# One slot per pair of heads in a float32 attention block: the order of the products on TensorE

## The chip, the core and the metric

The kernel runs on one core of a Trainium2 chip. The metric is the time of one execution on the device, in microseconds (us). TensorE (PE in the profile; PEld is its loading of weights) multiplies and writes into PSUM, eight banks of 128 x 512 float32 numbers. VectorE (DVE), ScalarE (ACT) and GpSimd (POOL) do the rest; the first two read PSUM, POOL works in SBUF alone. The engines run in parallel, each through its own list of instructions in order, and wait for one another by semaphores.

## What is computed

A transformer block on x of shape (8, 512, 128): eight rows of 512 tokens. The reference, cut to what matters:

```python
h = _layernorm(x, axis=-1) * (1 + ca) + sa
q = einsum('bpm,hmd->bphd', h, Q_w) + Q_b      # 16 heads of 64; k and v alike
logits = einsum('bqhd,bkhd->bhqk', q, k) / 8
scores = softmax(where(causal, -1e5, logits))
attn = einsum('bhqk,bkhd->bqhd', scores, v)
x = x + ga * (einsum('bqhd,hdm->bqm', attn, O_w) + O_b)
h = _layernorm(x, axis=-1) * (1 + cb) + sb
x = x + gb * ffn(h)                            # 4 rounds of a top-2 mixture of 4 experts
```

## The kernel before

The kernel has two stages: attention over the eight rows, then the experts (not touched). In attention a row has 8 **pairs** of heads. TensorE's work for a pair is of these kinds, and the letters are used from here on:

- **S**, scores: four tiles of 128 queries, tile i against (i+1)·128 keys, both heads at once, one on each half of the array's rows (L492, `scores`). Banks 2 and 3 before.
- **T**, transposes: ten 128 x 128 blocks of probabilities per head, in chunks 0, 1, 2 of 4, 3 and 3 blocks (L523, `turn`). Banks 4 and 5 in turn.
- **I**, items: q and k of a later pair, and one v tile, each three passes 512 wide of split numbers (L451 to L453, `item`). Banks 0 and 1 in turn.
- **V**, values: eight products, both heads at once, one on each half of the array's columns, widths 512, 384, 256, 128 (L507, `values`). Bank 6.
- **P**, the pair's share of the output projection, three passes as an item (`project`). Bank 7.

The other engines serve each pair: DVE takes the minima of each score tile and its masked, scaled copy into `neg_s` (L858, `minima`), copies chunks 1 and 2 of the transposes (L865), adds the bias to k (L842) and inverts the sums (L872); ACT takes eight exponentials (L723), copies chunk 0 (L735), q, v and the values (L701, L706, L729); POOL scales the probabilities by the inverted sums (L1129) and splits the values for P (L1136, L1138).

A row is walked in 16 **steps**, two per pair. The order inside a step is written out by hand in `ORDER`, per engine and for even and odd steps; `ITEMS` says which items stand in which step, `AT` where the work of a row as a whole stands (gate, residual, layer norms, their transposes). An even step takes score tiles 0 and 3 of one pair, an odd step tiles 1 and 2 of the next (`TILE_ORDER`). Values of pair p are computed in two parts, over the two steps of the next pair, and projected one pair later. Rows 1 to 6 are a loop on every engine; rows 0 and 7 and the run-in (steps 6 to 15 of a row -1) are written out around it.

The waits that matter: a score tile waits until the tile before it in the same banks is reduced (`dve_min`); the first chunk of transposes waits for POOL's scaling (`pool_prob`); P waits for POOL's split (`pool_alo`).

Of the kernel before, what the change touches and what calls it, by code (L numbers as in the profile page):

```python
# [22 lines left out]
def adaln_block(nc, ins, out):  # L23
# [30 lines left out]
        [("k", 2, 0), ("v", 3, 0)],  # L54
        [("q", 3, 0)],
        [("k", 3, 0)],
        [("q", 4, 0), ("v", 4, 0)],
        [("k", 4, 0)],
        [("q", 5, 0), ("v", 5, 0)],
        [("k", 5, 0)],  # L60
        [("q", 6, 0), ("v", 6, 0)],
        [("k", 6, 0), ("v", 7, 0)],
        [("q", 7, 0), ("h2", 0, -1)],
        [("k", 7, 0), ("h", 0, 1)],
        [("q", 0, 1)],
        [("k", 0, 1), ("v", 0, 1)],
        [("q", 1, 1), ("v", 1, 1)],
        [("k", 1, 1)],
        [("q", 2, 1), ("v", 2, 1)],
# [3 lines left out]

    ORDER = {
        "pe": (
            [("scores", 0), ("turn", 0), ("turn", 1), ("items", 0), ("scores", 1), ("turn", 2), ("items", 1),
             ("values", 0), ("project", 0)],
            [("scores", 0), ("turn", 0), ("turn", 1), ("items", 0), ("turn", 2), ("scores", 1), ("items", 1),
             ("values", 0)],
        ),  # L80
        "act": (
            [("turn", 0), ("scores", 0), ("items", 0), ("items", 1), ("scores", 1)],
            [("turn", 0), ("scores", 0), ("scores", 1), ("items", 0), ("values", 0), ("items", 1)],
        ),
        "dve": (
            [("scores", 0), ("turn", 1), ("items", 0), ("inverse", 0), ("scores", 1), ("items", 1), ("turn", 2)],
            [("scores", 0), ("turn", 1), ("items", 0), ("inverse", 0), ("scores", 1), ("items", 1), ("turn", 2)],
        ),
# [3 lines left out]
    ACT_ITEMS = ("q", "v")  # L92
    TILE_ORDER = ((0, 3), (1, 2))


    AT = {
        "project6": 0, "project7": 2, "gate": 3, "add": 4, "moments2": 4,
        "root2": 7, "normal2": 7, "moments1": 6, "root1": 7, "normal1": 8,
    }

    FLAT = [(step, item) for step in range(H) for item in ITEMS[step]]
    assert len(FLAT) % 2 == 0
    H_STEP = next(step for step, item in FLAT if item[0] == "h")

# [4 lines left out]
    with ExitStack() as whole:  # L109
# [142 lines left out]
        def bank_of(n):  # L252
            return ps[n % 2]

        def bank_free(eng, n, b):

            back = n - 2
            while True:
                step, (kind, index, rel) = FLAT[back % len(FLAT)]
                row = b + rel + (back // len(FLAT))  # L260
                if there(row):
                    break
                back -= 2
                if back < -2 * len(FLAT):
                    return
            after(eng, act_item[kind] if kind in ACT_ITEMS else dve_item[kind], nth(kind, index, row))

        first = {}
        for n, (step, item) in enumerate(FLAT):
            first.setdefault(step, n)  # L270

        def items(b, u):
            return [(first[u] + i, kind, index, b + rel)
                    for i, (kind, index, rel) in enumerate(ITEMS[u]) if there(b + rel)]

        def scored(b, u):

            pair = u // 2 + 1 + u % 2
            return (b, pair) if pair < PAIRS else (b + 1, pair - PAIRS)

        def scored_before(b, u):

            return scored(b, u - 1) if u else scored(b - 1, H - 1)

        def tile_count(b, pair, i, h):

            half = 0 if i in TILE_ORDER[1] else 1
            return ((b * PAIRS + pair) * 2 + half) * 4 + TILE_ORDER[1 - half].index(i) * 2 + h

        def half_count(b, pair, u):  # L290

            return (b * PAIRS + pair) * 2 + 1 - u % 2

        def weighted(b, u):

            return (b, u // 2 - 1) if u >= 2 else (b - 1, PAIRS - 1)
# [152 lines left out]
        def _(pe):  # L449
# [11 lines left out]
            for j in range(6):  # L461
                last = nc.tensor.matmul(ps[3][:, j * B:(j + 1) * B], wmod_raw[:, j * D:(j + 1) * D], siluT, start=True, stop=True)
            last.then_inc(su_pe, 1)

            def item(b, n, kind, index, row):
                bank_free(pe, n, b)
                bank = bank_of(n)
# [13 lines left out]
                if kind in ("h", "h2"):  # L481
                    turn_normal(kind, row, bank)

            def scores(b, pair, i):
                if i == TILE_ORDER[1][0]:
                    for kind in ("q", "k"):
                        after(pe, act_item[kind] if kind in ACT_ITEMS else dve_item[kind], nth(kind, pair, b))
                after(pe, dve_min, tile_count(b, pair, i, 0))
                tok, keys = slice(i * P, (i + 1) * P), slice(0, (i + 1) * P)
                for h in range(2):  # L490
                    half = slice(DH * h, DH * (h + 1))
                    nc.tensor.matmul(ps[2 + h][:, keys], q_sb[pair % 2][half, tok], k_sb[pair % 2][half, keys],  # L492
                                     start=True, stop=True).then_inc(pe_s, 1)

            def values(b, pair, part):
                if part == 0:
                    if pair % (PAIRS // 2) == 0:
                        after(pe, act_item["v"], nth("v", TILES * (pair * 2 // PAIRS) + TILES - 1, b))
                    after(pe, act_pt, (b * PAIRS + pair) * 2 + 2)
                    after(pe, act_att, b * PAIRS + pair)  # L500
                else:
                    after(pe, dve_pt, (b * PAIRS + pair) * 4 + 4)
                for j in ((0,) if part == 0 else (1, 2, 3)):
                    for h in range(2):
                        head = pair * 2 + h
                        v = slice(head % (H // 2) * DH, (head % (H // 2) + 1) * DH)
                        last = nc.tensor.matmul(ps[6][h * DH:(h + 1) * DH, j * P:S], v_sb[head * 2 // H][:, j, v],  # L507
                                                pt[head % 4][:, PT_OFF[j]:PT_OFF[j] + S - j * P],
                                                start=(j == 0), stop=(j == 3))
                if part == 1:  # L510
                    last.then_inc(pe_pv, 1)

            def turn(b, u, c):
                if c == 0:
                    after(pe, pool_prob, (b * PAIRS + u // 2) * 2 + 2)
                if c == 2:
                    after(pe, act_pt, b * H + u + 1)
                else:
                    after(pe, dve_pt, (b * H + u) * 2 + c - 1)
                bank = ps[4 + (u * 3 + c) % 2]  # L520
                for z, (i, j) in enumerate(CHUNKS[c][0]):
                    col = P_OFF[i] + j * P
                    last = nc.tensor.transpose(bank[:, z * P:(z + 1) * P], prob[:, u % 4, col:col + P], ident[:, :])  # L523
# [27 lines left out]
            def step(b, u):  # L551
                if u == AT["add"] and there(b - 1):
                    turn_gated(b - 1)
                todo = items(b, u)
                for part, i in ORDER["pe"][u % 2]:
                    if part == "scores" and there(scored(b, u)[0]):
                        scores(*scored(b, u), TILE_ORDER[u % 2][i])
                    if part == "turn" and there(b):
                        turn(b, u, i)
                    if part == "values" and there(weighted(b, u)[0]):  # L560
                        values(*weighted(b, u), u % 2)
                    if part == "items":
                        for what in (todo[1:] if i else todo[:1]):
                            item(b, *what)
                    if part == "project":
                        if u == AT["project6"] and there(b - 1):
                            project(b - 1, PAIRS - 2)
                        if u == AT["project7"] and there(b - 1):
                            project(b - 1, PAIRS - 1)
                        if u >= 4 and u % 2 == 0 and there(b):  # L570
                            project(b, (u - 4) // 2)


            for u in range(6, H_STEP + 1):
                step(-1, u)
            pe.wait_ge(ld_bias, 16 * 6)
            nc.tensor.transpose(ps[2][:, 0:NROWS], rows, ident[0:NROWS, 0:NROWS]).then_inc(su_pe, 1)
            for u in range(H_STEP + 1, H):
                step(-1, u)
            for u in range(H):  # L580
                step(0, u)
            with pe.Fori(1, B - 1) as b:
                for u in range(H):
                    step(b, u)
            for u in range(H):
                step(B - 1, u)
# [664 lines left out]
```

## Time and profile before

| | us |
|---|---|
| median of 3 runs | 1540.72 (1540.67 to 1541.1) |
| the profiled execution | 1541.04 |
| its span, first to last instruction | 1539.3 |
| TensorE busy | 1495.2 |
| ScalarE busy | 1073.7 |
| VectorE busy | 1024.4 |
| GpSimd busy | 648.4 |

Busy time is the union of an engine's instructions. A matmul's recorded end is modelled, and matmuls overlap; so the time that a piece of TensorE's work takes is read from its start to the start of the next piece. The expert stage fills the span from about 761 us on.

### The profile page before, as it was taken

The numbers are of one execution on the slowest core, as the hardware profiler recorded it, in microseconds if no ns is written. First come the engines' busy times: TensorE is split into PE (matmuls) and PEld (weight loads), VectorE is DVE, ScalarE is ACT, GpSimd is POOL, SyncE is SP. The second block draws the span as 40 slices with busy tenths as digits, with TensorE's granted clock in tenths as the row PEclk, the third lists the DMA queues.
The fourth block names the chain that finished last, engine by engine and source line by source line (L and its number), as shares of the span: only waits on it lengthen the run. The fifth ranks groups of instructions, "written<-read, shape, count | busy, mean of one in ns | idle before, by whom it ended". The sixth has DMA issues, their size and how long they took to land.

```text
span 1539.3 us, 28200 instructions
## 1 busy us (share of the span) xinstructions
PE 1495.2 (97%) x7694; PEld 1036.4 (67%) x7694; DVE 1024.4 (67%) x2737; ACT 1073.7 (70%) x2460; POOL 648.4 (42%) x875
## 2 busy tenths in 40 slices
PE   6999999999999999999899999999999999999998
PEld 3555555555555555555478887878878788788886
DVE  4666757666675766766567676666766667767665
ACT  4666666666666666666567877878778787787775
POOL 3554555555555655655523323223232232232332
PEclk9999999999999999999999999999999999999999
DMA  7000000000000000000011111101111011110111
GB/s 175 2 1 1 2 1 0 1 0 0 1 0 1 0 0 1 0 1 1 1 50 34 55 45 46 63 28 55 52 38 62 28 55 55 35 62 32 51 56 42
DMA packets 35623, 43.64 MB, mean 28 GB/s; under 512 B 11285, under 2 KB 16970, under 8 KB 35530
## 3 DMA queue, kind: packets, MB, share of 16 engines
q1 hardware_dynamic: 35386, 42.28, 8.6%
q14 instruction: 69, 0.57, 0.1%
q8 instruction: 24, 0.39, 0.1%
q10 hardware_dynamic: 144, 0.39, 0.1%
HBM read 40.31 MB, written 2.36 MB: 28 GB/s over the span
## 4 chain that ended last, share of the span: by engine, by line
PE 83%; issue 7%; POOL 2%; DVE 2%; ACT 2%; DVEq 0%; POOLq 0%; ACTq 0%
PE bank L492 12%; PE bank L523 10%; PE bank L507 10%; PE bank L636 6%; PE bank L612 6%; PE bank L638 6%; PE bank L637 6%; PE bank L614 6%; PE bank L613 6%; PE bank L451 5%; PE bank L453 4%; PE bank L452 4%; POOL cur L1188 2%; PE bank L597 1%; PE bank L622 1%
## 5 line engine op out<-in xcount | busy, mean ns | idle before, releaser
L1015 DVE TENSOR_TENSOR hid_lo<-bank,hid_hi 128x512 fp32r<-128x512 f32 x512 | 340.8, 688 | 223.9 <-ACT hid_hi L780 215.4
L775 ACT ACTIVATE bank<-bank,biasT 128x512 f32<-128x512 f32 x512 | 340.0, 664 | 169.4 <-PE bank L614 166.9
L1188 POOL TENSOR_TENSOR cur<-cur,share 128x512 f32<-128x512 f32 x128 | 165.0, 1289 | 519.4 <-DVE share L1023 519.2
L723 ACT ACTIVATE prob<-neg_s,negmax 128x256 f32<-128x256 f32 (+3 forms) x512 | 284.0, 558 | 137.4 <-DVE negmax L858 137.3
L858 DVE CUSTOM_DVE_ANT_0 neg_s<-bank,mask 128x256 f32<-128x256 f32 (+3 forms) x512 | 238.2, 490 | 212.8 <-PE bank L492 142.5
L1129 POOL TENSOR_SCALAR prob<-prob,rinv 128x256 f32<-128x256 f32 (+3 forms) x512 | 262.8, 532 | 180.9 <-DVE rinv L872 179.2
L780 ACT CAST hid_hi<-bank 128x512 fp32r<-128x512 f32 x512 | 290.9, 602 | 0.0
L492 PE MATMUL bank<-k_sb,q_sb 64*128 64x256 f32 (+3 forms) x1024 | 209.0, 485 | 6.9 <-DVE negmax L858 6.6
L612 PE MATMUL bank<-cur_hi,w_hi 128*128 128x512 f32 x512 | 204.7, 400 | 9.5 <-DVE hid_lo L1015 7.7
L636 PE MATMUL bank<-hid_hi,w_hi 128*128 128x512 f32 x512 | 204.4, 399 | 1.3 <-DVE share L1023 1.3
L613 PE MATMUL bank<-cur_lo,w_hi 128*128 128x512 f32 x512 | 201.0, 393 | 0.0
L614 PE MATMUL bank<-cur_hi,w_lo 128*128 128x512 f32 x512 | 200.9, 392 | 0.0
L638 PE MATMUL bank<-hid_hi,w_lo 128*128 128x512 f32 x512 | 200.8, 392 | 0.0
L637 PE MATMUL bank<-hid_lo,w_hi 128*128 128x512 f32 x512 | 200.5, 392 | 0.0
L523 PEld LDWEIGHTS bank<-ident,prob 128*128 128x128 f32 x1280 | 140.2, 140 | 88.0 <-issue 55.9
L523 PE MATMUL bank<-ident,prob 128*128 128x128 f32 x1280 | 192.3, 281 | 2.1 <-ACT pt L735 1.4
L507 PE MATMUL bank<-pt,v_sb 128*64 128x512 f32 (+3 forms) x1024 | 166.1, 445 | 0.9 <-ACT att L729 0.9
L865 DVE COPY pt<-bank 128x384 f32<-128x384 f32 x256 | 142.0, 555 | 24.1 <-PE bank L523 20.9
L492 PEld LDWEIGHTS bank<-k_sb,q_sb 64*128 64x128 f32 x1024 | 77.6, 185 | 79.0 <-issue 66.7
L735 ACT COPY pt<-bank 128x512 f32<-128x512 f32 x128 | 75.0, 586 | 68.5 <-PE bank L523 68.5
L612 PEld LDWEIGHTS bank<-cur_hi,w_hi 128*128 128x128 f32 x512 | 96.9, 189 | 30.7 <-DVE hid_lo L1015 5.5
L638 PEld LDWEIGHTS bank<-hid_hi,w_lo 128*128 128x128 f32 x512 | 96.9, 189 | 21.3
(125 smaller groups left out, 1947.7 us busy)
## 6 DMA issues: line engine op xcount, KB each, us to landing
cwb<-expert_weights SPq DMA_DIRECT2D x128, 256.0 KB, 3.7
out_x<-x_sb SPq DMA_DIRECT2D x8, 256.0 KB, 2.3
w_raw<-in_L_ffn_W SPq DMA_DIRECT2D x1, 1024.0 KB, 13.4
prob<-in_L_attn_Q_w SPq DMA_DIRECT2D x1, 512.0 KB, 5.7
prob<-in_L_attn_K_w SPq DMA_DIRECT2D x1, 512.0 KB, 7.4
prob<-in_L_attn_V_w SPq DMA_DIRECT2D x1, 512.0 KB, 4.4
prob<-in_L_attn_O_w SPq DMA_DIRECT2D x1, 512.0 KB, 5.9
expert_weights<-cwT SPq DMA_DIRECT2D x32, 8.0 KB
```

The costliest lines, as they stand in the source:

```text
L492: nc.tensor.matmul(ps[2 + h][:, keys], q_sb[pair % 2][half, tok], k_sb[pair % 2][half, keys], start=True, stop=True).then_inc(pe_s, 1)
L507: last = nc.tensor.matmul(ps[6][h * DH:(h + 1) * DH, j * P:S], v_sb[head * 2 // H][:, j, v], pt[head % 4][:, PT_OFF[j]:PT_OFF[j] + S - j * P],
L523: last = nc.tensor.transpose(bank[:, z * P:(z + 1) * P], prob[:, u % 4, col:col + P], ident[:, :])
L612: nc.tensor.matmul(ps[c][:, :], w1_hi[:, e, w], cur_hi[k][:, :], start=True, stop=False)
L613: nc.tensor.matmul(ps[c][:, :], w1_hi[:, e, w], cur_lo[k][:, :], start=False, stop=False)
L614: nc.tensor.matmul(ps[c][:, :], w1_lo[:, e, w], cur_hi[k][:, :], start=False, stop=True).then_inc(pe_hid, 1)
L636: last = nc.tensor.matmul(y[:, :], w2_hi[:, e, c, :], hid_hi[n % 2][:, c, :], start=(c == 0), stop=False)
L637: last = nc.tensor.matmul(y[:, :], w2_hi[:, e, c, :], hid_lo[n % 2][:, c, :], start=False, stop=False)
L638: last = nc.tensor.matmul(y[:, :], w2_lo[:, e, c, :], hid_hi[n % 2][:, c, :], start=False, stop=(c == FC - 1))
L775: nc.scalar.activation(ps[c][:, :], ps[c][:, :], ACT.Gelu_apprx_tanh, bias=biasT[:, b1:b1 + 1]).then_inc(act_hid, 1)
L780: nc.scalar.copy(hid_hi[n % 2][:, c, :], ps[c][:, :]).then_inc(act_hi, 1)
L1015: nc.vector.tensor_tensor(hid_lo[n % 2][:, c, :], ps[c][:, :], hid_hi[n % 2][:, c, :].bitcast(F32), ALU.subtract).then_inc(dve_lo, 1)
```

## The change

A row is walked in 8 **slots**, one per pair, and each engine has one order for all. In slot s TensorE takes tiles 1 and 2 of the scores of pair s+1, the three chunks of the first head of pair s, tiles 0 and 3 of the scores, the three chunks of the second head, all items of the slot, P of pair s-2, and at the slot's end V of pair s-1 whole. Banks: score tiles 0 and 1 use banks 0 and 1, tiles 2 and 3 banks 2 and 3, and the items use these banks too (q 0, k 1, v 2 or 3); chunks 0, 1, 2 have banks 4, 5, 6; V shares bank 4 with chunk 0. So V now also waits for ACT's copy of chunk 0 of the second head, and an item for the minima of the tile that last used its bank (`bank_read`). The two layer norms' moments stand together at the start of DVE's slot 3, both normalisations in slot 4. The counts of products and of the other engines' operations per row stay. The run-in has one slot of scores before the first transposes, where it had two and a half steps.

```diff
     ITEMS = [
-        [("k", 2, 0), ("v", 3, 0)],
-        [("q", 3, 0)],
...
+        [("q", 2, 0), ("k", 2, 0), ("v", 3, 0)],
...
+        [("q", 6, 0), ("k", 6, 0), ("v", 7, 0)],
+        [("q", 7, 0), ("k", 7, 0)],
+        [("q", 0, 1), ("k", 0, 1), ("v", 0, 1), ("v", 1, 1)],
+        [("q", 1, 1), ("k", 1, 1), ("v", 2, 1)],
     ]
     ORDER = {
...
+        "pe": [("scores", 1), ("scores", 2), ("turn", 0), ("turn", 1), ("turn", 2), ("scores", 0), ("scores", 3),
+               ("turn", 3), ("turn", 4), ("turn", 5), ("items", 0), ("project", 0), ("rows", 0), ("values", 0)],
+        "act": [("scores", 1), ("turn", 0), ("scores", 2), ("scores", 0), ("scores", 3), ("turn", 3), ("items", 0),
+                ("values", 0)],
+        "dve": [("rows", 0), ("scores", 1), ("scores", 2), ("turn", 1), ("turn", 2), ("scores", 0), ("scores", 3),
+                ("turn", 4), ("inverse", 0), ("rows", 1), ("turn", 5), ("items", 0), ("rows", 2), ("inverse", 1)],
+        "pool": [("rows", 0), ("split", 0), ("inverse", 0), ("inverse", 1)],
     }
...
+                if i in (0, 3):
+                    after(pe, dve_min, tile_count(row, pair, i, 0) - 2)
...
+                if there(b):
+                    after(pe, act_pt, b * H + 2 * s + 2)
                 else:
-                    after(pe, dve_pt, (b * PAIRS + pair) * 4 + 4)
-                for j in ((0,) if part == 0 else (1, 2, 3)):
+                    after(pe, act_att, row * PAIRS + pair)
+                after(pe, dve_pt, (row * PAIRS + pair) * 4 + 4)
+                for j in range(TILES):
```

TensorE, the middle of a pair of row 0 before. L523 is T, L492 S, L451 to L453 an item (`wv_hi`: the v tile), L507 V:

```order
L523 MATMUL bank<-ident,prob 128x128 x3
L492 MATMUL bank<-k_sb,q_sb 128x384 x2
L451 MATMUL bank<-wv_hi,h_hi 128x512
L452 MATMUL bank<-wv_lo,h_hi 128x512
L453 MATMUL bank<-wv_hi,h_lo 128x512
L507 MATMUL bank<-pt,v_sb 64x384 x2
L507 MATMUL bank<-pt,v_sb 64x256 x2
L507 MATMUL bank<-pt,v_sb 64x128 x2
L492 MATMUL bank<-k_sb,q_sb 128x128 x2
L523 MATMUL bank<-ident,prob 128x128 x7
```

TensorE, a slot of row 0 in the changed kernel, from its first score tile (L458 is S, L489 T, L403 to L405 an item):

```order
L458 MATMUL bank<-k_sb,q_sb 128x256 x2
L458 MATMUL bank<-k_sb,q_sb 128x384 x2
L489 MATMUL bank<-ident,prob 128x128 x10
L458 MATMUL bank<-k_sb,q_sb 128x128 x2
L458 MATMUL bank<-k_sb,q_sb 128x512 x2
L489 MATMUL bank<-ident,prob 128x128 x10
L403 MATMUL bank<-h_hi,wq_hi 128x512
L404 MATMUL bank<-h_lo,wq_hi 128x512
L405 MATMUL bank<-h_hi,wq_lo 128x512
```

The same slot's end and the next one's start (L474 is V; the three rows ahead are P):

```order
L403 MATMUL bank<-att_hi,wo_hi 128x512
L404 MATMUL bank<-att_lo,wo_hi 128x512
L405 MATMUL bank<-att_hi,wo_lo 128x512
L474 MATMUL bank<-pt,v_sb 64x512 x2
L474 MATMUL bank<-pt,v_sb 64x384 x2
L474 MATMUL bank<-pt,v_sb 64x256 x2
L474 MATMUL bank<-pt,v_sb 64x128 x2
L458 MATMUL bank<-k_sb,q_sb 128x256 x2
```

Score tiles stand two and two, transposes ten and ten, the items in one run that P continues, and V in one piece.

ScalarE, the last two steps of row 0 before, up to the loop's branch:

```order
L735 COPY pt<-bank 128x512
L723 ACTIVATE prob,sums<-neg_s,negmax 128x128 x2
L723 ACTIVATE prob,sums<-neg_s,negmax 128x512 x2
L735 COPY pt<-bank 128x512
L723 ACTIVATE prob,sums<-neg_s,negmax 128x256 x2
L723 ACTIVATE prob,sums<-neg_s,negmax 128x384 x2
L701 ACTIVATE q_sb<-bank,biasT 128x512
L729 ACTIVATE att<-bank,biasT 128x512
L706 COPY v_sb<-bank 128x512
```

ScalarE, the last slot of row 0 in the changed kernel:

```order
L682 ACTIVATE prob,sums<-neg_s,negmax 128x256 x2
L693 COPY pt<-bank 128x512
L682 ACTIVATE prob,sums<-neg_s,negmax 128x384 x2
L682 ACTIVATE prob,sums<-neg_s,negmax 128x128 x2
L682 ACTIVATE prob,sums<-neg_s,negmax 128x512 x2
L693 COPY pt<-bank 128x512
L664 ACTIVATE q_sb<-bank,biasT 128x512
L669 COPY v_sb<-bank 128x512
L688 ACTIVATE att<-bank,biasT 128x512
```

The copy of chunk 0 of the second head (the second `pt`) now stands behind all eight exponentials, and the copy of the values is the last of the slot.

## Rows read from the trace of the kernel before

**Rows 1.** The page, part 1: busy us, share of the span, instructions.
```profile
PE 1495.2 (97%) x7694; PEld 1036.4 (67%) x7694; DVE 1024.4 (67%) x2737; ACT 1073.7 (70%) x2460; POOL 648.4 (42%) x875
```
**Rows 2.** Windows (us, each engine's busy us, clock, DMA): a row; the attention's end.
```profile
212.80:304.60 91.80, 91.22 (x526) 51.23 (x524) 61.14 (x214) 58.94 (x170) 51.17 (x83) 1.00 0.00 1
...
740.00:762.00 22.00, 16.94 (x105) 9.21 (x102) 6.25 (x17) 8.17 (x20) 10.94 (x16) 1.00 0.01 1
```
**Rows 3.** Timeline of PE (start us, busy us, what, count): one pair.
```profile
339.32 0.49 PE L492 MATMUL bank<-k_sb,q_sb 64*128 64x128 f32 x4
339.75 0.98 PE L523 MATMUL bank<-ident,prob 128*128 128x128 f32 x7
340.49 0.48 PE L451 MATMUL bank<-h_hi,wk_hi 128*128 128x512 f32 x1
...
341.36 1.13 PE L492 MATMUL bank<-k_sb,q_sb 64*128 64x512 f32 x4
342.42 0.55 PE L523 MATMUL bank<-ident,prob 128*128 128x128 f32 x3
342.90 1.08 PE L507 MATMUL bank<-pt,v_sb 128*64 128x512 f32 x4
343.91 0.50 PE L451 MATMUL bank<-att_hi,wo_hi 128*128 128x512 f32 x1
...
344.80 0.70 PE L492 MATMUL bank<-k_sb,q_sb 64*128 64x256 f32 x4
345.44 0.98 PE L523 MATMUL bank<-ident,prob 128*128 128x128 f32 x7
346.17 0.48 PE L451 MATMUL bank<-h_hi,wq_hi 128*128 128x512 f32 x1
346.49 0.39 PE L452 MATMUL bank<-h_lo,wq_hi 128*128 128x512 f32 x1
346.72 0.40 PE L453 MATMUL bank<-h_hi,wq_lo 128*128 128x512 f32 x1
346.95 0.49 PE L523 MATMUL bank<-ident,prob 128*128 128x128 f32 x3
347.37 0.92 PE L492 MATMUL bank<-k_sb,q_sb 64*128 64x384 f32 x4
348.22 0.50 PE L451 MATMUL bank<-wv_hi,h_hi 128*128 128x512 f32 x1
...
349.13 1.51 PE L507 MATMUL bank<-pt,v_sb 128*64 128x384 f32 x12
350.57 0.49 PE L492 MATMUL bank<-k_sb,q_sb 64*128 64x128 f32 x4
```
**Rows 4.** Chain that ended last (start us, us, what): the loop's turn, two rows.
```profile
212.25 2.01 issue
...
304.08 1.95 issue
```
**Rows 5.** The page, part 5: groups of minima and exponentials, with mean ns of one.
```profile
L723 ACT ACTIVATE prob<-neg_s,negmax 128x256 f32<-128x256 f32 (+3 forms) x512 | 284.0, 558 | 137.4 <-DVE negmax L858 137.3
L858 DVE CUSTOM_DVE_ANT_0 neg_s<-bank,mask 128x256 f32<-128x256 f32 (+3 forms) x512 | 238.2, 490 | 212.8 <-PE bank L492 142.5
```
**Rows 6.** Timeline of DVE and POOL in the pair of rows 3.
```profile
348.47 0.56 DVE L858 CUSTOM_DVE_ANT_0 neg_s<-bank,mask 128x384 f32<-128x384 f32 x1 [0.88 <-PE bank L492]
...
348.95 0.55 DVE L858 CUSTOM_DVE_ANT_0 neg_s<-bank,mask 128x384 f32<-128x384 f32 x1
...
347.89 2.05 POOL L1129 TENSOR_SCALAR prob<-prob,rinv 128x128 f32<-128x128 f32 x4 [0.78 <-DVE rinv L872]
```
**Rows 7.** Timeline of PE, the end of attention.
```profile
755.31 1.08 PE L507 MATMUL bank<-pt,v_sb 128*64 128x512 f32 x4 [0.88 <-ACT att L729]
757.38 0.50 PE L451 MATMUL bank<-att_hi,wo_hi 128*128 128x512 f32 x1 [0.99 <-POOL att_lo L1138]
...
761.17 1.03 PE L597 MATMUL bank<-wg_sb,cur 128*128 128x4 f32 x8 [1.39 <-ACT cur L798]
```

More of the change, by code:

```diff
@@ L70, in adaln_block @@
     ]
     ORDER = {
[L75 to L84, printed above, removed]
@@ L250, in nth, with items, bank_of, scored @@
             return b * per_row + index + 1
[L252 to L283, printed above, removed]
-        def tile_count(b, pair, i, h):
[L287 to L296, printed above, removed]
+        def items(b, s):
+            return [(kind, index, b + rel) for kind, index, rel in ITEMS[s] if there(b + rel)]
+        def bank_of(kind, index):
+            return {"q": 0, "k": 1, "v": 3 if index == 1 else 2, "h": 3, "h2": 3}[kind]
+        def scored(b, s):
+            return (b, s + 1) if s + 1 < PAIRS else (b + 1, 0)
+        def weighted(b, s):
+            return (b, s - 1) if s else (b - 1, PAIRS - 1)
+        def projected(b, s):
+            return (b, s - 2) if s >= 2 else (b - 1, PAIRS + s - 2)
+        def tile_count(b, pair, i, h):
+            return (b * PAIRS + pair) * 8 + TILE_ORDER.index(i) * 2 + h
         ROWS = 2
@@ L461, in _, with bank_read, item @@
             for j in range(6):
-                last = nc.tensor.matmul(ps[3][:, j * B:(j + 1) * B], wmod_raw[:, j * D:(j + 1) * D], siluT, start=True, stop=True)
+                last = nc.tensor.matmul(ps[5][:, j * B:(j + 1) * B], wmod_raw[:, j * D:(j + 1) * D], siluT, start=True, stop=True)
             last.then_inc(su_pe, 1)
-            def item(b, n, kind, index, row):
-                bank_free(pe, n, b)
-                bank = bank_of(n)
+            def bank_read(bank, b, s):
+                row, pair = scored(b, s)
+                if there(row):
+                    after(pe, dve_min, tile_count(row, pair, 0 if bank < 2 else 3, bank % 2) + 1)
+            def item(b, s, kind, index, row):
+                bank_read(bank_of(kind, index), b, s)
+                bank = ps[bank_of(kind, index)]
                 if kind in ("q", "k", "v") and index == 0 and isinstance(row, int) and row == 0:
@@ L480, in item, with scores @@
                     three(bank[:, :], h_hi[:, tok], h_lo[:, tok], w_hi["wv"][:, cols], w_lo["wv"][:, cols]).then_inc(pe_item[kind], 1)
[L481 to L488, printed above, removed]
+            def scores(b, s, i):
+                row, pair = scored(b, s)
+                if i == 1:
+                    after(pe, act_item["q"], nth("q", pair, row))
+                    after(pe, dve_item["k"], nth("k", pair, row))
+                if i == 2:
+                    late = [index + rel * 2 * TILES for kind, index, rel in ITEMS[s - 1] if kind == "v"]
+                    if late:
+                        after(pe, act_item["v"], nth("v", late[-1], b - 1 if s == 0 else b))
+                    if s == 5:
+                        after(pe, dve_item["h2"], b)
+                    if s == 6 and there(b + 1):
+                        after(pe, dve_item["h"], b + 2)
+                if i in (0, 3):
+                    after(pe, dve_min, tile_count(row, pair, i, 0) - 2)
                 tok, keys = slice(i * P, (i + 1) * P), slice(0, (i + 1) * P)
@@ L574, in _, with step @@
-            for u in range(6, H_STEP + 1):
-                step(-1, u)
-            pe.wait_ge(ld_bias, 16 * 6)
[L577 to L581, printed above, removed]
+            def step(b, s):
+                for part, i in ORDER["pe"]:
+                    if part == "scores" and there(scored(b, s)[0]):
+                        scores(b, s, i)
+                    if part == "turn" and there(b):
+                        turn(b, 2 * s + i // 3, i % 3)
+                        if s == 2 and i == 2 and there(b - 1):
+                            turn_gated(b - 1)
+                    if part == "values" and there(weighted(b, s)[0]):
+                        values(b, s)
+                    if part == "items":
+                        for what in items(b, s):
+                            item(b, s, *what)
+                    if part == "project" and there(projected(b, s)[0]):
+                        project(*projected(b, s))
+                    if part == "rows" and s == 4 and there(b - 1):
+                        bank_read(3, b, s)
+                        turn_normal("h2", b - 1, ps[3])
+                    if part == "rows" and s == 5 and there(b + 1):
+                        bank_read(3, b, s)
+                        turn_normal("h", b + 1, ps[3])
@@ L582, in _ @@
+            step(-1, 5)
+            pe.wait_ge(ld_bias, 16 * 6)
+            nc.tensor.transpose(ps[4][:, 0:NROWS], rows, ident[0:NROWS, 0:NROWS]).then_inc(su_pe, 1)
+            for s in (6, 7):
+                step(-1, s)
+            for s in range(PAIRS):
+                step(0, s)
             with pe.Fori(1, B - 1) as b:
[L583 to L586, printed above, removed]
+                for s in range(PAIRS):
+                    step(b, s)
@@ L587, in _ @@
+            for s in range(PAIRS):
+                step(B - 1, s)
             step(B, 0)
-            step(B, 1)
             def gate(k, r, q):
@@ L716, in exps @@
                     after(act, dve_min, tile_count(b, pair, i, h) + 1)
-                    if first and h == 1:
-                        row, late = (b, pair - 2) if pair >= 2 else (b - 1, pair + PAIRS - 2)
-                        if there(row):
-                            after(act, pe_t, (row * H + 2 * late + 1) * 3 + n + 2)
-                    if isinstance(b, int) and b == 0 and pair < 2 and i == TILE_ORDER[1][0]:
+                    if isinstance(b, int) and b == 0 and pair < 2 and i == TILE_ORDER[0]:
                         act.wait_ge(dve_wlo if pair == 0 else pool_wlo, h + 1)
-                    nc.scalar.activation(prob[:, head % 4, w], neg_s[n][:, h, 0:(i + 1) * P], ACT.Exp, scale=-1.0,
+                    nc.scalar.activation(prob[:, head % 4, w], neg_s[i // 2][:, h, 0:(i + 1) * P], ACT.Exp, scale=-1.0,
                                          bias=negmax[:, h, i:i + 1], accum_out=sums[:, head % 4, i:i + 1]).then_inc(act_exp, 1)
@@ L728, in attended, with turned, step @@
                 after(act, pool_alo, b * PAIRS + pair - 1)
-                nc.scalar.activation(att[pair % 2][:, :], ps[6][:, :], ACT.Identity,
+                nc.scalar.activation(att[pair % 2][:, :], ps[4][:, :], ACT.Identity,
                                      bias=biasT[:, VB + pair:VB + pair + 1]).then_inc(act_att, 1)
-            def turned(b, u, c):
-                after(act, pe_t, (b * H + u) * 3 + c + 1)
-                dst, width = CHUNKS[c][1], len(CHUNKS[c][0]) * P
-                nc.scalar.copy(pt[u % 4][:, dst:dst + width],
-                               ps[4 + (u * 3 + c) % 2][:, 0:width]).then_inc(act_pt, 1)
-            def step(b, u):
-                todo = items(b, u)
-                for part, i in ORDER["act"][u % 2]:
-                    if part == "scores" and there(scored(b, u)[0]):
-                        exps(*scored(b, u), TILE_ORDER[u % 2][i])
+            def turned(b, u):
+                after(act, pe_t, (b * H + u) * 3 + 1)
+                nc.scalar.copy(pt[u % 4][:, 0:S], ps[4][:, :]).then_inc(act_pt, 1)
+            def step(b, s):
+                for part, i in ORDER["act"]:
+                    if part == "scores" and there(scored(b, s)[0]):
+                        exps(*scored(b, s), i)
+                        if s == H_SLOT and i == TILE_ORDER[0] and there(b + 1):
+                            normed(b + 1)
                     if part == "turn" and there(b):
-                        turned(b, u, i)
-                    if part == "values" and u % 2 == 1 and there(weighted(b, u)[0]):
-                        attended(*weighted(b, u))
+                        turned(b, 2 * s + i // 3)
+                    if part == "values" and there(weighted(b, s)[0]):
+                        attended(*weighted(b, s))
                     if part == "items":
-                        for what in (todo[1:] if i else todo[:1]):
-                            item(b, *what)
-            for u in range(6, H_STEP + 1):
-                step(-1, u)
+                        for what in items(b, s):
+                            item(*what)
+            normed(0)
             split("wv")
@@ L907, in modulate2, with rows_ @@
                                         modT[:, 3, bass.ds(row, 1)], ALU.mult, ALU.add).then_inc(dve_item["h2"], 1)
[L909 to L910 removed]
+            def rows_(b, s, i):
+                if (s, i) == (2, 0) and there(b - 1):
                     gate_attention(b - 1)
[L912 to L913 removed]
+                if (s, i) == (2, 1) and there(b - 1):
                     add_attention(b - 1)
[L915 to L925 removed]
+                if (s, i) == (3, 0) and there(b - 1):
@@ L932, in step @@
-                if u == AT["normal1"] and there(b + 1):
+                if (s, i) == (4, 1) and there(b + 1):
                     normalise(b + 1, norm1, mv1, rstd1, pool_rstd1, dve_norm1)
+                if (s, i) == (4, 2) and there(b - 1):
+                    modulate2(b - 1, ps[3])
+                if (s, i) == (5, 2) and there(b + 1):
+                    modulate1(b + 1)
+            def step(b, s):
+                for part, i in ORDER["dve"]:
+                    if part == "scores" and there(scored(b, s)[0]):
+                        minima(*scored(b, s), i)
+                    if part == "turn" and there(b):
+                        turned(b, 2 * s + i // 3, i % 3)
+                    if part == "inverse" and there(scored(b, s)[0]):
+                        inverse(*scored(b, s), i)
+                    if part == "items":
+                        for kind, index, row in items(b, s):
+                            if kind == "k":
+                                key(index, row)
+                    if part == "rows":
+                        rows_(b, s, i)
@@ L955, in _ @@
             dve.wait_ge(su_dve, 6)
-            for u in range(AT["normal1"] + 1, H_STEP + 1):
-                step(-1, u)
+            rows_(-1, 5, 2)
             for n, name in enumerate(("wq", "wk")):
@@ L1126, in normalise @@
                     head = (2 * pair + h) % 4
[L1127 removed]
+                    for i in TILE_ORDER[2 * n:2 * n + 2]:
                         w = slice(P_OFF[i], P_OFF[i + 1])
```

256 lines of the change are left out of this document (93 added, 163 removed), and 3 rows, old and new, of the table ITEMS.

## The prediction

> **What bounds the kernel now.** I read the page's busy times first: TensorE is busy for 97% of the span, no other engine for more than 70% [rows 1]. A busy TensorE can still be a badly used one, so the next view is the windows: in one row of attention (91.8 us) TensorE is idle for 0.58 us, at the full clock, while DVE, ACT and POOL work 61, 59 and 51 us [rows 2]. So TensorE's own list sets the pace, and only what makes that list shorter, or a new wait in it, counts. The timeline of TensorE over one pair shows where the time of the list goes [rows 3]: take each piece from its start to the next one's start. The pair lasts from 339.32 to 350.57, 11.25 us, and the pieces change kind 14 times. The chain that ended last has a hole of 2 us once a row, where DVE turns its loop; from the end of one hole to the end of the next is 306.03 - 214.26 = 91.77 us, the time of a row [rows 4].
>
> **What a change of kind costs.** All from [rows 3]. Transposes: seven after S are busy 0.98, three 0.55, so one is 0.108. Three between I and S take 0.42, that is 0.10 more than 3 x 0.108: leaving T for S costs 0.10. Three between S and V take 0.48: entering from S costs another 0.06. Seven between S and I take 0.74, as 7 x 0.108 would (0.76); what the next item loses there (its first pass 0.32, where the second takes 0.23) is within the same 0.1, so between T and I a change is almost free. An item between T and T takes 0.78, before S or V about 0.1 more, after S 0.91. Scores take 0.43, 0.64, 0.85, 1.06 for widths 128 to 512: 0.21 for each 128 columns and 0.22 besides. By that 0.21, V of width 512 should take 0.85 and takes 1.01; V of 384, 256 and 128 together should take 1.28 and take 1.44: each piece of V pays 0.16 for entering and leaving.
>
> **The sum for a slot.** Before: S 2.97, T 0.74 + 0.48 + 0.73 + 0.42 = 2.37, items 0.87 + 0.78 + 0.91 = 2.56, P 0.89, V 1.01 + 1.44 = 2.45; together 11.24. After, with the same products:
> S 2.97 (as now: two tiles in a row are taken to cost no more than the tile does beside other kinds).
> T: ten between S and S 0.48 + 7 x 0.108 = 1.24, ten between S and I 0.74 + 3 x 0.108 = 1.06; together 2.30.
> Items and P are one run of twelve passes: 0.78 + 9 x 0.23 + 0.10 for the step to V = 2.95, against 3.45.
> V in one piece: 2.45 - 0.16 = 2.29.
> Together 10.51: 0.73 less per slot, with 6 changes of kind. A row also has 12 transposes of its own (1.3 us): 8 x 10.51 + 1.3 = 85.4 us, against 91.77. Part of the difference is the idle 0.58 of [rows 2], which followed DVE's hole; in the new order that hole falls where DVE has nothing to do (below).
>
> **The one price that no row shows** is that of a score tile straight after a score tile, and of V on V where the width changes. From both sides: nothing, as taken, since a tile's two passes, with different weights, follow each other within these numbers; or as much as leaving T costs, 0.10, twice a slot, and 0.16 that V doesn't save. I take nothing, since the nearest row is a run of equal passes (items, 0.23 each, whatever weights they load); the other end makes 0.36 x 64 = 23 us. The Trainium skill, TensorEngine Tiling (Array Packing), Key Properties, says that changing the tiling mode, not just the tile, drains the array. S (half the rows) and V (half the columns) are such modes and T and I share one, which agrees with T to I being almost free; by it two tiles of S in a row cost nothing, and the sum stands; were the 0.10 a price of new weights and banks, the time would be the 23 us longer.
>
> **New waits, walked through one slot** (us from its first score, by the pieces above): tiles 1 and 2 at 0 and 0.64, T 1.49, tiles 0 and 3 at 2.73 and 3.15, T 4.21, items 5.28, P 7.4, V 8.2, end 10.5.
> Tile 3 waits for both minima of tile 2. Before, from the start of that tile on TensorE (347.37 [rows 3]) to the end of its second minimum (348.95 + 0.55 [rows 6]) took 2.13. In the slot tile 3 comes 0.85 + 1.24 + 0.43 = 2.52 after tile 2: 0.4 to spare, the tightest place.
> V waits for ACT's copy of chunk 0 of the second head, behind all exponentials. Tile 3's minima end about 2.6 after its start (2.13, and 0.21 and 0.26 for the width; estimate), so at 5.8; two exponentials of some 0.7 (0.56 is the mean over widths [rows 5]) bring 6.6, the copy 7.2. V comes at 8.2: 1.0 to spare.
> The next slot's first T, at 10.5 + 1.5 = 12.0, waits for POOL's scaling. DVE has the minima (8 x 0.49 = 3.9 [rows 5]), four copies of 0.5, k at 7.0 when its product is done; the second inversion stands behind k at 7.8; POOL's two scalings of 2.05 [rows 6] start at 6.4, so they end at 10.5: 1.5 to spare. In slot 4 the two normalisations push k and both behind it by 2.8 us (with the modulation): scaling ends at 12.5 of a slot that is 11.0 long, where T is due at 12.45. So 0.1 to 0.3 us a row is lost there.
> Values are copied from 10.6 to 11.3, T needs bank 4 at 12.0. P waits for POOL's split, which starts when the values are copied (0.8 of the slot) and takes 1.9: 2.7, needed at 7.4. Items wait for the minima of tiles 0 and 3, done by 4.4 and 5.8, needed at 5.3 and 6.7 (h 0 of tile 3, 5.2).
> Moments of both norms (3.3 us) stand at the start of DVE's slot 3. DVE ends slot 2 at 8.7 and the first minimum of slot 3 is due at 11.9: they fit, with 0.1 to 0.3 us of delay that tile 3's spare 0.4 takes up. DVE's 2 us hole at the loop's turn [rows 4] falls in the same sort of gap (7.8 to 11.4); that cover is gone if DVE's slot grows by 1.5 us.
>
> **The ends.** In the run-out V and P depend on each other. Before, V of a pair ended at 755.31 - 0.88 = 754.43 and P of that pair came at 757.38, 2.95 later, with another V in between [rows 7]. Now P of pair 6 stands ahead of V of pair 7 and nothing is between: TensorE waits about 2.9 us. Slots 6 and 7 have no items to cover ACT's copy and POOL's scaling: about 1 us each. In exchange those rows lose changes of kind too. The run-in has less before the first transposes; the work isn't gone, only waits between. I put that at 0 to 5 us of gain, 3 taken. Ends together: 3 - 4 = about -1.
>
> **The sum.** Per row 91.77 - 85.4 - 0.3 = 6.0. Eight rows 48, ends -1: 47 us. Profiled execution 1541.04 - 47 = 1494. Its distance to the median is 0.3, so 1494 for the median too. The expert stage is untouched.
>
> **Rivals.**
> Forecast: junctions go, the waits stay covered. 1486 to 1501. Chance 0.68. For it: [rows 2], idle 0.6%, and equal pieces that last the same in every pair.
> Same kinds side by side don't save (the other end above): 1494 + 23 = 1517, with part of it 1505. Chance 0.12.
> Waits take the place: the minima of tile 2 or POOL's scaling end late. For it: 0.4 us is little, and a slot 0.73 shorter gives every other engine less time; against: DVE, ACT and POOL have 7.6, 7.4 and 6.4 us of work in 10.5. At 0.1 to 0.6 us a slot, 1500 to 1532. Chance 0.13.
> Better than forecast (run-in, or less than 0.22 besides the columns for a second tile): 1478 to 1486. Chance 0.02.
> Slower than before: V behind ACT's copy. It costs nothing up to 1.0 us of lateness and the whole gain at 1.0 + 0.73; from there each 0.1 us is 6 us, so a copy 2.2 us late makes 1541 + 0.47 x 64 = 1571. The copy stands behind eight exponentials that each wait for a minimum, so DVE's lateness reaches it. Against: ACT would have to lose 2 us in a slot in which it has 3 spare. Chance 0.03.
> The clock: were transposes side by side too little work to hold the clock at 2.4 GHz, TensorE would fall to 1.2. A tenth of attention's 713 us at half speed is up to 71 us more: 1565. Against: from 740 to 762 us transposes and values alone, with 5 us of 22 idle, ran at clock 1.00 [rows 2]. Chance 0.02. The Trainium skill, TensorE: Matmul & The Clock Gate, Part 4, says that transposes don't count as busy for the clock in the same way; that window does not bear it out for this mix.
> That the change doesn't do what it says is excluded: the lists above show the order.
>
> **How the numbers follow.** 1494 is the likeliest case. The range 1484 to 1517 holds the forecast (0.68), most of the second case and half of the third. Faster by over 0.2% (below 1537.6; less than 0.2% is what a measurement here can't tell from none): 0.68 + 0.12 + 0.13 + 0.02 less a little for waits that eat everything = 0.94. Slower 0.05, same 0.01.
>
> **What would show it.** A slot on TensorE of 10.5 us, a row of 85.7, attention's end near 714 instead of 761.17 [rows 7]; the second tile of S 0.21 x width / 128 + 0.22 after its start; items every 0.23 through P; V 2.29. Wrong: idle of TensorE before tile 3 with DVE named, before T with POOL named, before V with ACT named, or a clock under 1.00.

## The result, and the profile after

The changed kernel takes 1477.23 us (median of 4 runs, 1474.64 to 1479.4) against 1540.91: a ratio of 0.9583, interval 0.9564 to 0.9601. That is 64 us less. The prediction had 47 less (1494), and 1477 lies below its range (1484 to 1517): right in direction and kind, too small in size.

The page of the changed kernel, part 1, answers to [rows 1]:

```profile
PE 1425.1 (97%) x7694; PEld 1059.2 (72%) x7694; DVE 1008.6 (68%) x2737; ACT 1069.9 (73%) x2460; POOL 650.2 (44%) x875
```

TensorE does the same 7694 products in 70 us less of busy time. The windows (us, busy us of PE, PEld, DVE, ACT, POOL, clock, DMA) show one row, as in [rows 2]:

```profile
240.00:323.70 83.70, 82.51 (x525) 54.19 (x525) 59.37 (x216) 58.45 (x170) 51.31 (x83) 1.00 0.00 0
```

A row takes 83.70 us, not 91.77, and not the 85.7 of the prediction; TensorE is idle for 1.19 us of it. The timeline of TensorE over one slot answers to [rows 3]. L458 is S, L489 T, L403 to L405 items and P, L474 V:

```profile
286.96 1.35 PE L458 MATMUL bank<-k_sb,q_sb 64*128 64x256 f32 x8
288.24 1.31 PE L489 MATMUL bank<-ident,prob 128*128 128x128 f32 x10
289.48 1.38 PE L458 MATMUL bank<-k_sb,q_sb 64*128 64x128 f32 x8
290.79 1.31 PE L489 MATMUL bank<-ident,prob 128*128 128x128 f32 x10
291.86 0.48 PE L403 MATMUL bank<-h_hi,wq_hi 128*128 128x512 f32 x1
292.18 0.39 PE L404 MATMUL bank<-h_lo,wq_hi 128*128 128x512 f32 x1
292.41 0.40 PE L405 MATMUL bank<-h_hi,wq_lo 128*128 128x512 f32 x1
292.64 0.39 PE L403 MATMUL bank<-h_hi,wk_hi 128*128 128x512 f32 x1
...
294.48 0.40 PE L405 MATMUL bank<-att_hi,wo_lo 128*128 128x512 f32 x1
294.80 2.38 PE L474 MATMUL bank<-pt,v_sb 128*64 128x512 f32 x16
297.11 1.35 PE L458 MATMUL bank<-k_sb,q_sb 64*128 64x256 f32 x8
```

From start to next start, against the prediction's sum:

| piece | before | predicted | measured |
|---|---|---|---|
| S, tiles 1 and 2 | 0.64 + 0.85 | 1.49 | 1.28 |
| S, tiles 0 and 3 | 0.43 + 1.06 | 1.49 | 1.31 |
| T, two tens | 2.37 | 2.30 | 1.24 + 1.07 = 2.31 |
| items and P | 3.45 | 2.95 | 2.94 |
| V | 2.45 | 2.29 | 2.31 |
| slot | 11.25 | 10.51 | 10.15 |

Every piece lands within 0.02 us but the scores: two tiles in a row take 0.2 less than two tiles apart. That is the whole of what was missed in an ordinary slot.

The waits of TensorE (what, waited for: us in total, times, longest):

```profile
PE bank L489 <- POOL prob L1086: 11.2, 9, 1.5
...
PE bank L403 <- POOL att_lo L1095: 3.0, 1, 3.0
...
PE bank L458 <- ACT q_sb L664: 1.0, 2, 0.8
PE bank L474 <- ACT pt L693: 1.0, 1, 1.0
...
PE bank L458 <- DVE negmax L810: 0.7, 1, 0.7
```

In rows 1 to 6 one wait is left, before the first transposes of slot 5, 1.18 to 1.21 us each time. DVE and POOL in slot 4 show where it comes from (timeline, columns as in [rows 6]):

```profile
323.71 3.01 DVE L841 TENSOR_SCALAR norm<-x_sb,mv,rstd 128x128 f32 x8
326.64 0.54 DVE L817 COPY pt<-bank 128x384 f32<-128x384 f32 x1
327.11 0.73 DVE L795 TENSOR_SCALAR k_sb<-bank,biasT 128x512 f32<-128x512 f32 x1
327.77 0.80 DVE L857 TENSOR_SCALAR cur_all<-bank,modT 128x512 f32 x1
328.49 0.16 DVE L823 RECIPROCAL rinv<-sums 128x4 f32<-128x4 f32 x1
```
```profile
328.85 2.06 POOL L1086 TENSOR_SCALAR prob<-prob,rinv 128x128 f32<-128x128 f32 x4 [2.72 <-DVE rinv L823]
```

Eight normalisations hold DVE for 2.93 us (323.71 to 326.64), the second inversion stands behind them, and POOL's scaling ends at 330.9, when the transposes start (330.97).

The end of attention on TensorE, as in [rows 7]:

```profile
686.27 2.38 PE L474 MATMUL bank<-pt,v_sb 128*64 128x512 f32 x16
691.60 0.75 PE L403 MATMUL bank<-att_hi,wo_hi 128*128 128x512 f32 x1 [2.95 <-POOL att_lo L1095]
...
693.13 3.33 PE L474 MATMUL bank<-pt,v_sb 128*64 128x512 f32 x16
697.85 1.23 PE L561 MATMUL bank<-wg_sb,cur 128*128 128x4 f32 x8 [1.39 <-ACT cur L754]
```

Attention ends at 697.85 instead of 761.17: the 63 us are all in this stage. P of pair 6 and V of pair 7 run slowly here, V in 3.33 us where it takes 2.38 elsewhere. The window over the two shows the clock with it; its clock column, the last but two, is TensorE's granted clock as a share of 2.4 GHz:

```profile
691.60:696.46 4.86, 4.86 (x19) 2.12 (x19) 0.00 (x0) 0.00 (x0) 0.00 (x0) 0.65 0.00 0
```

TensorE had been idle for 2.95 us before them, and the clock, 1.00 until then, fell to 0.53 in 691.60 to 693.10. That makes the two pieces about 1.5 us longer.

### The profile page after: what moved, and what is told of

The parts are those of the page before. It is cut to its first block, busy times and chain, and to the rows that moved or that the text cites. A ratio compares the mean times of both kernels' runs of the same rounds, so it can differ in the third digit from the quotient of the medians.

```text
span 1475.7 us, 28082 instructions
## 1 busy us (share of the span) xinstructions
PE 1425.1 (97%) x7694; PEld 1059.2 (72%) x7694; DVE 1008.6 (68%) x2737; ACT 1069.9 (73%) x2460; POOL 650.2 (44%) x875
## 4 chain that ended last, share of the span: by engine, by line
PE 80%; issue 8%; DVE 4%; POOL 4%; ACT 2%; SPq 0%; DMA 0%; DVEq 0%; POOLq 0%; ACTq 0%
PE bank L489 10%; PE bank L458 10%; PE bank L474 9%; PE bank L600 7%; PE bank L576 6%; PE bank L577 6%; PE bank L602 6%; PE bank L578 6%; PE bank L601 6%; PE bank L403 4%; PE bank L405 4%; PE bank L404 3%; POOL cur L1150 2%; POOL prob L1086 1%; PE bank L561 1%
## 5 line engine op out<-in xcount | busy, mean ns | idle before, releaser
L810 DVE CUSTOM_DVE_ANT_0 neg_s<-bank,mask 128x256 f32<-128x256 f32 (+3 forms) x512 | 231.3, 488 | 172.2 <-PE bank L458 134.5
L489 PEld LDWEIGHTS bank<-ident,prob 128*128 128x128 f32 x1280 | 138.6, 142 | 94.6 <-issue 63.8
L489 PE MATMUL bank<-ident,prob 128*128 128x128 f32 x1280 | 169.1, 279 | 11.2 <-POOL prob L1086 11.2
L458 PE MATMUL bank<-k_sb,q_sb 64*128 64x256 f32 (+3 forms) x1024 | 175.1, 460 | 1.9 <-ACT q_sb L664 1.0
L688 ACT ACTIVATE att<-bank,biasT 128x512 f32<-128x512 f32 x64 | 44.0, 687 | 161.5 <-PE bank L474 161.5
L474 PE MATMUL bank<-pt,v_sb 128*64 128x512 f32 (+3 forms) x1024 | 152.9, 441 | 1.0 <-ACT pt L693 1.0
L817 DVE COPY pt<-bank 128x384 f32<-128x384 f32 x256 | 134.6, 547 | 14.1 <-PE bank L489 14.0
L474 PEld LDWEIGHTS bank<-pt,v_sb 128*64 128x64 f32 x1024 | 68.1, 137 | 91.1 <-issue 80.4
L600 PEld LDWEIGHTS bank<-hid_hi,w_hi 128*128 128x128 f32 x512 | 96.7, 189 | 21.1 <-DVE share L980 1.7
```

What stands on the lines that cost most here:

```text
L458: nc.tensor.matmul(ps[2 * (i // 2) + h][:, keys], q_sb[pair % 2][half, tok], k_sb[pair % 2][half, keys], start=True, stop=True).then_inc(p ...
L474: last = nc.tensor.matmul(ps[4][h * DH:(h + 1) * DH, j * P:S], v_sb[head * 2 // H][:, j, v], pt[head % 4][:, PT_OFF[j]:PT_OFF[j] + S - j * P],
L489: last = nc.tensor.transpose(ps[4 + c][:, z * P:(z + 1) * P], prob[:, u % 4, col:col + P], ident[:, :])
L600: last = nc.tensor.matmul(y[:, :], w2_hi[:, e, c, :], hid_hi[n % 2][:, c, :], start=(c == 0), stop=False)
```

## Experiments

Two theories of the 0.22 us that a score tile takes beside its columns. TILE, the prediction's: each tile pays it. RUN: a run of tiles pays it once, for entering and leaving. Each kernel below is the changed kernel with the edit shown. The kernel before took 1541.56 and 1541.59 us beside these runs, against 1540.91 above, so the times can be set against 1477.23.

### A run of scores pulled apart

```diff
-  "pe": [..., ("scores", 0), ("scores", 3), ("turn", 3), ("turn", 4), ...
+  "pe": [..., ("scores", 0), ("turn", 3), ("scores", 3), ("turn", 4), ...
```

> The changed kernel with the second pair of score tiles pulled apart on TensorE: tile 0, the first chunk of the second head's transposes, tile 3 (64 slots, one more piece of S and of T in each). Theory RUN: the 0.22 us that a score tile takes beside its columns is paid once for a run of tiles, on entering and leaving; so pulling one run apart costs 0.2 more, and 0.16 for leaving and entering the transposes: 0.36 a slot, 23 us, less 3 to 5 us of the wait on POOL in slot 5 that a longer slot shortens: 1495 to 1498 against 1477.5, and tiles 0 and 3 take 0.43 and 1.06. Theory TILE (the prediction's): the 0.22 belongs to every tile wherever it stands, and only the 0.16 is paid: 10 us less the same relief, 1483 to 1486. In both, tile 3's first pass may wait 0.05 for the copy of chunk 0.

Measured: 1507.39 us (ratio 0.9775, 0.9753 to 0.9798), 30 more than the changed kernel. TensorE's timeline, the middle of a slot 6 (with work of the row on ACT):

```profile
269.17 1.31 PE L489 MATMUL bank<-ident,prob 128*128 128x128 f32 x10
270.42 0.49 PE L458 MATMUL bank<-k_sb,q_sb 64*128 64x128 f32 x4
271.39 0.66 PE L489 MATMUL bank<-ident,prob 128*128 128x128 f32 x4 [0.48 <-ACT pt L693]
271.97 1.13 PE L458 MATMUL bank<-k_sb,q_sb 64*128 64x512 f32 x4
273.03 0.88 PE L489 MATMUL bank<-ident,prob 128*128 128x128 f32 x6
```

Tile 3 takes 1.06 again (271.97 to 273.03). Tile 0 takes 0.97 with the wait of 0.48 behind it, and 0.42 in a slot without that wait. Slots without row work last 10.48 against 10.15, 0.33 more: RUN had 0.36, TILE 0.16. The total went beyond both, so it can't decide between them; the slot does. A row is 4.1 us longer, of which 8 x 0.33 = 2.6 is the split. Waits add 0.9: 0.48 before chunk 0 in slot 6, shown above (the copy of chunk 0 comes late behind ACT's copy of h), 0.30 at the same place in slot 3, and before the transposes of slot 5 1.34 instead of 1.18, where both theories had it shrink. The remaining half a us has no wait that the profile names. The relief expected in slot 5 was a mistake of mine in the expectation: tile 3's minima on DVE start 4.87 us into slot 4 instead of 4.08, and the second inversion behind them 11.42 instead of 10.64, while the slot grew by 0.55 only.

### A score tile more inside a run

```diff
+                if i == 2:
+                    ... the same two products once more, into the same banks
```

> The changed kernel with tile 2 of the scores (384 columns) multiplied twice in a row into the same banks, in every slot. Theory RUN: a tile more inside a run costs its columns alone, 3 x 0.21 = 0.64 a slot, 41 us, less 5 us of relief of the wait in slot 5: 1513. Theory TILE: 0.85 a slot, 54 us less 6: 1525.

Measured: 1512.29 us (0.9812, 0.9789 to 0.9835). L459 is the added tile:

```profile
287.13 0.70 PE L463 MATMUL bank<-k_sb,q_sb 64*128 64x256 f32 x4
287.66 0.81 PE L459 MATMUL bank<-k_sb,q_sb 64*128 64x384 f32 x4
288.31 0.81 PE L463 MATMUL bank<-k_sb,q_sb 64*128 64x384 f32 x4
289.05 1.31 PE L494 MATMUL bank<-ident,prob 128*128 128x128 f32 x10
```

Inside the run the tile of 384 takes 0.65 (287.66 to 288.31), as its columns alone would; the same tile between other kinds took 0.85 [rows 3]. The first of the run takes 0.53, the last 0.74. A slot is 10.77, 0.62 more. This is the plainest evidence: TILE falls, and its total (1525) with it. That the added tile repeats its neighbour's weights and banks is not what makes it cheap: in the changed kernel's own runs the second tile has other weights and other banks, and the run of 256 and 384 columns takes 1.28, which is 5 x 0.216 and 0.20 once.

### V in two pieces, P between

```diff
-  ("items", 0), ("project", 0), ("rows", 0), ("values", 0)],
+  ("items", 0), ("values", 0), ("project", 0), ("rows", 0), ("values", 1)],
```

> The changed kernel with V in two pieces: width 512 before P, the rest after P, at the slot's end. Both theories: a second piece of V pays 0.16 for entering and leaving, P pays 0.10 on entering after V and 0.10 on leaving to V: 0.36 a slot, 23 us, less 3 to 5 us of relief in slot 5: 1495 to 1498. Were the width's change inside V a price (the prediction's other end), V would already pay it and the split would cost 0.1 less, 1491.

Measured: 1504.5 us (0.9766, 0.9739 to 0.9793).

```profile
293.37 1.08 PE L475 MATMUL bank<-pt,v_sb 128*64 128x512 f32 x4
294.38 0.50 PE L403 MATMUL bank<-att_hi,wo_hi 128*128 128x512 f32 x1
...
295.27 1.52 PE L475 MATMUL bank<-pt,v_sb 128*64 128x384 f32 x12
296.71 1.35 PE L458 MATMUL bank<-k_sb,q_sb 64*128 64x256 f32 x8
```

V takes 1.01 and 1.44, as before, P 0.89, and an ordinary slot 10.50: 0.35 more, where 0.36 was expected. The change from width 512 to 384 inside V is free: had it cost 0.1, the split would have cost 0.26. The total is again above the expectation, by 7 to 10 us, for waits in slots near the row's own work: 0.8 us before the transposes and 0.4 before V in slot 5, 0.7 before the transposes in slot 6.

### P among the transposes

```diff
-  ("turn", 3), ("turn", 4), ("turn", 5), ("items", 0), ("project", 0), ...
+  ("turn", 3), ("turn", 4), ("project", 0), ("turn", 5), ("items", 0), ...
```

> The changed kernel with P moved from behind the items to between the last two chunks of transposes. If changes between transposes and three-pass products cost nothing, 1477.5 within 1 us. If any change of kind costs 0.1, two more of them a slot: 1490.

Measured: 1511.12 us (0.9803, 0.9778 to 0.9827): the number expected by neither. The timeline and the waits tell the two effects apart:

```profile
301.88 0.98 PE L489 MATMUL bank<-ident,prob 128*128 128x128 f32 x7
302.62 0.48 PE L403 MATMUL bank<-att_hi,wo_hi 128*128 128x512 f32 x1
...
303.39 0.49 PE L489 MATMUL bank<-ident,prob 128*128 128x128 f32 x3
303.64 0.47 PE L403 MATMUL bank<-h_hi,wq_hi 128*128 128x512 f32 x1
```
```profile
PE bank L403 <- POOL att_lo L1095: 13.5, 8, 3.0
PE bank L403 <- DVE x_sb L853: 13.0, 7, 1.9
```

In rows 1 to 6 slots without row work last 10.14 to 10.16, as in the changed kernel: changes between T and three-pass products are free, as claimed. What costs 34 us is that P now comes 2.5 us earlier (3.2 in slot 6): in slot 2 it waits 1.9 us for the residual of the last row, which DVE does only after the first inversion, and in slot 6 1.5 us for POOL's split, which stands behind POOL's work on the next row's h. P at the end of the items has slack that P among the transposes lacks. These waits are 23.5 us of it (13.0, and 13.5 less the 3.0 of the changed kernel). Another 6 are TensorE's clock. In four of the seven rows that wait in slot 2, the products behind the wait run at half of it, and the slot lasts 14.23 or 14.24 us; in the other three it lasts 12.63 to 12.66. The window behind one such wait:

```profile
403.80:407.08 3.28, 3.28 (x11) 2.51 (x10) 0.56 (x1) 0.62 (x1) 0.99 (x2) 0.50 0.00 0
```

### The copy that V waits for, made late

```diff
-  "act": [..., ("scores", 3), ("turn", 3), ("items", 0), ("values", 0)],
+  "act": [..., ("scores", 3), ("items", 0), ("turn", 3), ("values", 0)],
```

The first chunk of a slot then also waits for that copy.

> The changed kernel with ACT's copy of chunk 0 of the second head moved behind the copies of q and v, to test the spare time before V. In the changed kernel the copy ends 1.04 us before V. Behind q and v it would start when v's product is copied, 7.8 us into the slot, and end at 8.3 against V's start at 7.84: 0.55 a slot, 35 us, less 5 us of relief in slot 5: 1502 to 1512, with TensorE idle before V and ACT named. If V did not depend on it (the wait covered otherwise), 1477.

Measured: 1502.23 us (0.9738, 0.972 to 0.9755). TensorE, the V of one slot:

```profile
284.94 2.38 PE L474 MATMUL bank<-pt,v_sb 128*64 128x512 f32 x16 [0.55 <-ACT pt L694]
```

In rows 1 to 6 V waits 0.55 or 0.56 us in every slot that has nothing between P and V, as worked out, and not at all in slots 4 and 5, where the norms' transposes stand there. That makes 24.7 us in 45 waits instead of 35, so the total came out at the lower edge of the expectation; the relief in slot 5 was about 1 us and not 5. The dependence of the slower rival is real, and so is its cover: in the changed kernel the copy ends at 293.76 and V starts at 294.80, 1.04 to spare (the prediction had 1.0).

### The wait of slot 5 removed, and the end turned round

The first kernel moves both normalisations to the start of DVE's slot 4; the second also issues V of pair 7 before P of pair 6.

```diff
-                if (s, i) == (4, 1) and there(b - 1):
+                if (s, i) == (4, 0) and there(b - 1):
                     normalise(b - 1, norm2, mv2, rstd2, pool_rstd2, dve_norm2)
...
-            step(B, 0)
+            values(B, 0)
+            project(*projected(B, 0))
```

> The changed kernel with both normalisations of slot 4 moved on DVE from behind the first inversion to the slot's start, where DVE is idle for 3.6 us. If the 1.18 us that TensorE waits for POOL's scaling once a row (six rows) come from them, the wait goes and the time falls by 7 us: 1470. If the modulation and k alone already make the scaling late, some of the wait stays: 1473 to 1477.

Measured: 1469.43 us (0.9524, 0.9507 to 0.9541), 8 less than the changed kernel. Its window of a row has no idle time of TensorE left:

```profile
240.00:322.50 82.50, 82.50 (x526) 54.21 (x525) 59.90 (x215) 58.21 (x170) 51.11 (x84) 1.00 0.00 0
```

> As norms_early, and at attention's end V of pair 7 is issued before P of pair 6. The 2.95 us wait before that P is then filled by V's 2.3 us: 2.3 us less than norms_early, 1468. If the experts' opening waits for something else that ended later (weights, splits), less than 1 us of it shows.

Measured: 1466.11 us (0.9501, 0.9478 to 0.9524), the lowest of all; its slowest run, 1468.11, lies just below the fastest with the norms alone, 1468.97. Its end of attention:

```profile
680.99 2.37 PE L474 MATMUL bank<-pt,v_sb 128*64 128x512 f32 x16 [0.79 <-ACT att L689]
683.30 0.50 PE L403 MATMUL bank<-att_hi,wo_hi 128*128 128x512 f32 x1
...
684.75 1.03 PE L562 MATMUL bank<-wg_sb,cur 128*128 128x4 f32 x8 [0.49 <-ACT cur L755]
```

Attention ends at 684.75, against 690.66 with the norms alone, 5.9 us earlier. The edit has 4.7 of them, from the start of the V before: TensorE's waits there are 3.1 us shorter, and the last V takes 2.37 where it took 3.89 at a granted clock of 0.60; here the clock stays at 1.00 until 690. The other 1.2 lie in the first 20 us of the two profiled executions, ahead of anything that the edit touches. So the expected 2.3 left out a second wait (1.39 before the experts, now 0.49) and the clock. The medians differ by 3.3 only, the two profiled executions by 6.0, and the experts' stage takes 779.4 us in both.

## Why the prediction was wrong in size, and what held

**What bounds the kernel**: held. TensorE's list set the pace before and sets it after.

**What a change of kind costs**: held for T, items, P and V, each within 0.02 us a slot. The mis-sized term is S. From "Scores take 0.43, 0.64, 0.85, 1.06 for widths 128 to 512: 0.21 for each 128 columns and 0.22 besides" the 0.22 was carried into the sum as the tile's own ("S 2.97"). It is what a run pays: 2.59 were measured, 0.38 less. The very next sentences of the prediction read the same sort of excess in V, 0.16, as entering and leaving, and took it off once. For S the same reading was open and not made, though every score tile of [rows 3] stands alone between other kinds, so no row could show that the excess was the tile's own.

**The one price that no row shows**: its bounds were "nothing" and "0.10 more". Both ends were wrong on the same side: a second tile costs 0.2 less than it does alone. The prediction named this under "better than forecast" ("less than 0.22 besides the columns for a second tile") and gave it 0.02, so that the range left it out. The prediction cites the Trainium skill, TensorEngine Tiling (Array Packing), Key Properties, that changing the tiling mode drains the array. The runs agree in where the time is paid (0.33 for one more run of S, 0.35 for one more piece of V, nothing between T and I); none of them shows a drain itself. Taken to its end the statement would have said that S pays on entering and leaving its mode and not per tile.

**New waits**: the walk held in its order. Tile 3 of the scores, the tightest place, shows no wait in rows 1 to 6. V's spare was 1.04 (1.0). The wait for POOL in slot 5 was put at 0.1 to 0.3 and is 1.19. POOL's scaling ends 13.1 us after the start of slot 4 and not 12.5, since DVE's eight normalisations took 2.93, not about 2 as taken (POOL was scaling in 2.13 of those us); and T is due at 11.9 and not 12.45, since the scores are shorter. P at the end waited 2.95 (2.9 predicted).

**The sum**: a row 85.7 predicted, less 8 x 0.38 = 3.0, plus 0.9 of wait, is 83.6; measured 83.70. Over eight rows the missed 2.0 are 16 of the 17 us between 1494 and 1477. The ends cost about 1 us, as forecast (63.3 against 8 x 8.07 = 64.6), but 1.5 us of them are the fallen clock at the end of attention, which that sum did not have.

**Rivals**: "same kinds side by side don't save" fell (chance 0.12). The waits came in one slot of eight, 7 us in all. The clock stayed at 1.00 in the rows, also in transposes ten in a row, but it fell to 0.53 at attention's end, after the wait of 2.95 us. "Better than forecast" was given 0.02 and 1478 to 1486; the result ended just below that.

Reckoned back with the prices that the experiments measured, the change took two runs of scores out of four (0.33 each: 0.66) and one piece of V (0.35): 1.01 of the 1.10 us that a slot became shorter. Between themselves T and I change for nothing, so grouping the transposes and the items brought nothing but fewer borders with S and V.

## What to carry to other kernels

When a piece's time is width plus a constant, ask whether the constant belongs to the piece or to its borders; if all its rows have foreign neighbours, the trace can't say, and the range has to reach to the constant gone. Order TensorE's work by how the array is cut (half rows, half columns, whole), and leave what shares a cut in whatever order covers the waits. That the cut is what counts fits all prices here, but no run changed the cut alone. An edit that saves on TensorE also brings every deadline nearer: find the slot with the most side work and walk that one. And a new wait of TensorE of some us may cost more than its length: look at the clock behind it.

## Not expected of the hardware

A float32 score tile of 384 columns, both heads on half of the rows each, takes 0.65 us inside a run, 0.85 alone. The turn of a loop costs DVE 2.0 us in the chain before [rows 4] and appears in no wait of TensorE after, now that it falls in an idle stretch of DVE. In the kernel before four normalisations took 1.11 us while POOL was idle. In the changed kernel eight took 3.01 while POOL worked for 2.13 of them, and with the norms early eight took 3.50 while POOL worked for 2.9 of them. The three go together, but no run took POOL's work away alone, so the reason stays open. TensorE's granted clock fell to 0.50 behind a wait of 1.85 us in four of seven rows (P among the transposes), and not in the other three; behind waits of 1.50 us in the same kernel's slot 6 it stayed at 1.00.
